# A hybrid transformer block: buffer fills moved to ScalarE, constants in three packs, layer norms in halves, normalised values written straight to the 32-tile buffer

## The diff under test

The constants are concatenated on the host into three arrays and loaded with three transfers; `gamma`, `beta` and `bo` are stored already repeated over the 128 partitions. The input comes in three cuts from two queues. The fills of `kb`, `vp`, `vd`, `vE` and `qb` (`h`) become ScalarE copies, a sixteenth of each in every turn of the first expert loop, after the Gelus. A norm's Newton steps are split in two halves of 16 tiles, with other work between their steps. The normalised groups are written into `h` by VectorE, and the copies on ScalarE go. In the y stage VectorE adds `fh` straight from PSUM and multiplies by gamma; ScalarE normalises in two halves; GpSimd's addition of beta is cut in eight and moved behind the additive scores.

```diff
+PACKS = {"first": ("ident", "before", "head_of", "attr", "WrT"),
+         "second": ("WfT", "rwT", "gamma", "beta", "bo", "iota", "entry_p", "entry_t", "order"),
+         "third": ("WqT", "WqrT", "WkT", "WkrT", "WvT", "WoT", "causal_t", "cosq", "sinq", "cosk", "sink")}
...
+        X_CUTS = ((0, TILES // 4), (TILES // 4, TILES // 2), (TILES // 2, TILES))
...
         def _(sp):
             xt = a["x"].rearrange("(t p) d -> p t d", p=P)
-            for half in range(2):
-                s = slice(half * TILES // 2, (half + 1) * TILES // 2)
-                sp.dma_start(x[:, s, :], xt[:, s, :]).then_inc(x_in[half], 16)
-            for k in C:
-                sp.dma_start(C[k][:], a["c_" + k]).then_inc(const_in, 16)
...
+            for c, (t0, t1) in enumerate(X_CUTS[:2]):
+                sp.dma_start(x[:, t0:t1, :], xt[:, t0:t1, :]).then_inc(x_in[c], 16)
+            sp.wait_ge(x_in[2], 16)
+            for k in ("second", "third"):
+                sp.dma_start(packed[k][:], a["pack_" + k]).then_inc(late_in, 16)
+            sp.dma_start(causal[:], a["c_causal"]).then_inc(late_in, 16)
...
-                    sp.wait_ge(h_kept[r], g + 1)
+                    sp.wait_ge(xn_ready[r], g + 1)
                     sp.dma_start(rows[:, bass.ds(g * GT, GT), :], h[:, bass.ds(g * GT, GT), :]).then_inc(xn_out[r], 16)
...
         def _(pool):
-            pool.memset(kb[:], 0.0).then_inc(fills, 1)
-            pool.memset(vE[:], 1.0).then_inc(fills, 1)
-            pool.memset(vp[:], 0.0).then_inc(fills, 1)
-            pool.memset(vd[:], 0.0).then_inc(fills, 1)
...
-            pool.tensor_tensor(x[:], x[:], beta[:].unsqueeze(1).broadcast_to([P, TILES, D]), ALU.add)\
-                .then_inc(beta_added, 1)
+            pool.wait_ge(late_in, LATE)
+            pool.wait_ge(sr_done, GROUPS + 2)
+            for g in range(GROUPS):
+                x_g = x[:, g * GT:(g + 1) * GT, :]
+                pool.tensor_tensor(x_g, x_g, beta[:].unsqueeze(1).broadcast_to([P, GT, D]), ALU.add).then_inc(beta_added, 1)
...
-                pool.tensor_tensor(hg, hg, fh[:, tile(g), :].broadcast_to([P, GT, D]), ALU.add).then_inc(y_summed, 1)
...
-                pool.tensor_tensor(hg, hg, gamma[:].unsqueeze(1).broadcast_to([P, GT, D]), ALU.mult).then_inc(y_scaled, 1)
...
-            pool.memset(qb, 1.0).then_inc(fills, 1)
...
         def _(act):
+            t0, t1 = X_CUTS[2]
+            act.dma_start(packed["first"][:], a["pack_first"]).then_inc(const_in, 16)
+            act.dma_start(x[:, t0:t1, :], a["x"].rearrange("(t p) d -> p t d", p=P)[:, t0:t1, :]).then_inc(x_in[2], 16)
...
-                if r != 2:
-                    hold(xn_ready[r], g + 1)
-                    act.activation(h[:, bass.ds(g * GT, GT), :].rearrange("p t d -> p (t d)"),
-                                   xn[:, u].rearrange("p t d -> p (t d)"), ACT.Copy).then_inc(h_kept[r], 1)
...
+            def fill(G):
+                for buf, value in ((kb, zeros), (vp, zeros), (vd, zeros), (vE, onesf), (h, onesf)):
+                    dims = " ".join("abcd"[:len(buf.shape) - 1])
+                    v = buf[:].rearrange(f"p {dims} -> p ({dims})")
+                    if buf is h:
+                        v = v.bitcast(BF16)
+                    n = v.shape[1] // SGROUPS
+                    ins = act.activation(v[:, bass.ds(G * n, n)], value[:, 0:1].broadcast_to([P, n]), ACT.Copy)
+                ins.then_inc(fills, 1)
...
+                if r == 1:
+                    act.wait_ge(xn_out[1], 16 * GROUPS)
                 with act.Fori(0, SGROUPS) as G:
                     for c in range(FC):
                         act.wait_ge(h_ready[r], G * FC + (c + 1))
                         act.activation(hid[:, c], bank[1 + c], ACT.Gelu).then_inc(gelu_done[r], 1)
+                    if r == 1:
+                        fill(G)
...
         def _(dve):
+            def make_rstd(ln, half, between=lambda k: None):
+                s = slice(half * TILES // 2, (half + 1) * TILES // 2) if half < 2 else slice(0, TILES)
+                even, odd = stat6[:, s, 0:3], stat6[:, s, 3:6]
+                h0, h1, h2 = (halves[:, k, s] for k in range(3))
+                m, v, q, r, z = mean[:, s], vareps[:, s], root[:, s], rstd[:, s], seed[:, s]
+                ch = newton
+                dve.wait_ge(stat_done, ln * GROUPS + min(half + 1, 2) * HALF)
+                ch.did(dve.tensor_tensor(h0, even[:, :, 1], odd[:, :, 1], ALU.add))
+                ch.did(dve.tensor_tensor(h1, even[:, :, 1], odd[:, :, 1], ALU.subtract))
+                ch.did(dve.tensor_tensor(h2, even[:, :, 2], odd[:, :, 2], ALU.add))
+                between(0)
+                ch.settle()
...
+                for i in range(3):
+                    ch.did(dve.tensor_tensor(q, r, r, ALU.mult))
+                    between(5 + 3 * i)
                     ch.settle()
+                    ch.did(dve.scalar_tensor_tensor(q, q, -0.5, v, ALU.mult, ALU.mult))
+                    between(6 + 3 * i)
                     ch.settle()
+                    ch.did(dve.scalar_tensor_tensor(r, q, 1.5, r, ALU.add, ALU.mult))
+                    between(7 + 3 * i)
                     ch.settle()
...
-            def norm(r, post, lag):
+            def norm(r, post, lag, ln):
                 def body(g, u):
                     if have(g, 0):
-                        if later(g):
-                            dve.wait_ge(xT_ready[r], g + 1)
-                            if r != 2:
-                                dve.wait_ge(h_kept[r], g - 1)
                         for j in range(GT):
                             t = g * GT + j
-                            ins = dve.tensor_scalar(xn[:, u, j, :], flat(x[:, tile(t), :]), mean[:, tile(t)],
+                            ins = dve.tensor_scalar(flat(h[:, tile(t), :]), flat(x[:, tile(t), :]), mean[:, tile(t)],
                                                     rstd[:, tile(t)], ALU.subtract, ALU.mult)
                         ins.then_inc(xn_ready[r], 1)
...
+                def first_groups(k):
+                    if k % 4 == 0:
+                        body(k // 4, k // 4 % 2)
+                make_rstd(ln, 1, first_groups)
...
+            def second_half(k):
+                if k == 0:
+                    dve.wait_ge(x_in[2], 16)
+                tile_stats(x, TILES // 2 + k)
+            make_rstd(LN_X, 0, second_half)
...
+            def y_sum(g):
+                h_g = h[:, bass.ds(g * GT, GT), :]
+                dve.wait_ge(a_pe, 5 + g // GT)
+                row = bank[g // GT][:, g % GT * D:(g % GT + 1) * D]
+                dve.tensor_tensor(h_g, h_g, row.unsqueeze(1).broadcast_to([P, GT, D]), ALU.add).then_inc(y_summed, 1)
...
+            def add_y(g):
                 if have(g, 0):
                     x_g, y_g = (v[:, bass.ds(g * GT, GT), :] for v in (x, h))
+                    dve.wait_ge(y_normed, g + 1)
+                    dve.tensor_tensor(y_g, y_g, gamma[:].unsqueeze(1).broadcast_to([P, GT, D]), ALU.mult)\
+                        .then_inc(y_scaled, 1)
+                if have(g, 1):
+                    x_g, y_g = (v[:, bass.ds((g - 1) * GT, GT), :] for v in (x, h))
+                    dve.wait_ge(y_scaled, g)
                     dve.tensor_tensor(x_g, x_g, y_g, ALU.add).then_inc(y_added, 1)
+                if have(g, 2):
+                    group_stats(g - 2, y_added, g - 1)
...
+            make_rstd(LN_Y, 0, second_y)
+            make_negms(0)
+            y_sum(GROUPS - 1)
+            for t in range(TILES - GT, TILES):
+                y_stats(t)
+            make_rstd(LN_Y, 1)
+            make_negms(1)
+            dve.wait_ge(beta_added, GROUPS)
+            for g in range(GROUPS + 1):
+                add_y(g)
+            make_rstd(LN_1, 0, last_stats)
...
                 if there and s0 == 0:
+                    if isinstance(g0, int) and g0 == GROUPS - 1:
+                        make_rstd(LN_3, 0)
                     add_out(g0)
...
         def _(pe):
-                    ins = pe.transpose(bank[u][:, j * P:(j + 1) * P], xn[:, u, j, :], ident[:])
+                    src = xn[:, u, j, :] if r == 2 else h[:, g * GT + j, :]
+                    ins = pe.transpose(bank[u][:, j * P:(j + 1) * P], src, ident[:])
...
+            pe.wait_ge(late_in, LATE)
             pe.wait_ge(a_dve, 3)
```

More of the change, by code:

```diff
@@ L143, in hybrid_block @@
         bank += [psum(f"bank{k}", 512)[:, :] for k in range(4, 8)]
-        c_shapes = {"ident": P, "before": P, "iota": P, "entry_p": 1, "entry_t": TOPK * TILES, "order": E, "head_of": HA,
-                    "causal_t": P, "cosq": N, "sinq": N, "cosk": N, "sink": N}
-        C = {k: sb("c_" + k, [P, w]) for k, w in c_shapes.items()}
-        causal = sb("causal", [P, P], I32)
[L150 to L155, removed]
+        c_shapes = {"ident": P, "before": P, "head_of": HA, "attr": 1, "WrT": D,
+                    "WfT": D, "rwT": P, "gamma": D, "beta": D, "bo": D, "iota": P, "entry_p": 1, "entry_t": TOPK * TILES,
```

(154 more changed lines are left out.)

89 lines of the change are left out of this document (35 added, 54 removed).

## The computation

```python
def _layernorm(x):  # eps 1e-5
    m = mean(x); v = var(x)
    return (x - m) / sqrt(v + eps)

x = x + attn_a(_layernorm(x))   # additive attention; inside: y = h + fh, layer norm of y, times gamma, plus beta
x = x + ffn(_layernorm(x))      # 8 experts, top 2, entries sorted by expert, FF 512, gelu
x = x + attn_b(_layernorm(x))   # 16 heads, rotary, window 128, out @ Wo.T + bo
x = x + ffn(_layernorm(x))      # the same experts again

def attn_a(h):
    fr = h @ Wr.T
    p = softmax(sl + sr)        # sl is constant along the softmax and drops out
    fh = (p @ fr) @ Wf.T        # one row for each sequence
    y = h + fh
    return (y - mu) * rsqrt(var + eps) * gamma + beta
```

## Where the time went without the edit

| what | before |
|---|---|
| median of 3 runs | 906.44 us (903.45 to 907.54) |
| profiled execution, its own time | 906.87 us |
| span of its trace | 905.0 us |
| PE busy | 633.9 us (70%) |
| GpSimd (POOL) busy | 553.4 us (61%) |
| VectorE (DVE) busy | 481.4 us (53%) |
| ScalarE (ACT) busy | 447.7 us (49%) |
| GpSimd's share of the chain that ended last | 31% |
| TensorE's share of that chain | 23% |

### One profiled run, no edit

The page is one execution under the profiler, slowest core; times in us unless marked ns, Lnnn a source line. Parts: engine busy times, 40 slices in busy tenths (PEclk is TensorE's granted clock), DMA queues, the critical chain, the costliest instruction groups (busy, mean ns, idle before and its releaser), DMA issues.

```text
span 905.0 us, 18856 instructions
## 1 busy us (share of the span) xinstructions
PE 633.9 (70%) x5346; PEld 449.9 (50%) x5346; DVE 481.4 (53%) x1355; ACT 447.7 (49%) x1067; POOL 553.4 (61%) x547
## 2 busy tenths in 40 slices
PE   0850346887876901975999999999766578887750
PEld 0330333565644700543777777777554356655540
DVE  5536874111111137897999999999667111111106
ACT  0513322433333233667999999989443143334314
POOL 7056202677777644687877887778400577777744
PEclk9975575999999955996999999999885699999985
DMA  6000120122232250254333232221020122222216
GB/s 188 0 1 0 42 97 15 44 76 73 76 97 77 67 221 1 71 177 138 100 96 87 84 85 80 84 81 39 1 93 0 36 71 75 75 72 75 76 54 256
DMA packets 51969, 69.67 MB, mean 77 GB/s; under 512 B 8929, under 2 KB 38625, under 8 KB 51169
## 3 DMA queue, kind: packets, MB, share of 16 engines
q1 hardware_dynamic: 43744, 52.50, 18.3%
q0 software_dynamic: 8192, 16.79, 6.1%
HBM read 48.28 MB, written 20.97 MB: 77 GB/s over the span
## 4 chain that ended last, share of the span: by engine, by line
POOL 31%; PE 23%; issue 20%; DVE 9%; DMA 8%; SPq 3%; ACT 2%; POOLq 1%; DVEq 1%; ACTq 0%
POOL sb_results L649 14%; PE bank L1308 8%; POOL sb_results L570 7%; POOL y_dram L576 6%; DMA sb_results<-xn_dram,sb_tcol 5%; PE bank L1278 3%; PE ps_s L1300 2%; PE ps_s L1191 2%; PE ps_s L1287 1%; DMA qk_dram<-sb_results 1%; DMA sb_results<-y_dram 1%; DVE sb_results L1053 1%; PE ps_s L1255 1%; POOL sb_vp L637 1%; DVE sb_x L1079 1%
## 5 line engine op out<-in xcount | busy, mean ns | idle before, releaser
L570 POOL DMA_INDIRECT sb_results<-xn_dram,sb_tcol x128 | 122.7, 958 | 149.6 <-DVE sb_ecol L1032 111.8
L649 POOL TENSOR_TENSOR sb_results<-sb_results,sb_c_causal_t 128x512 f32<-128x512 f32 x128 | 163.6, 1279 | 40.9 <-ACT sb_results L795 39.2
L576 POOL DMA_INDIRECT y_dram<-sb_results,sb_ecol x128 | 125.2, 978 | 58.9 <-issue 37.1
L726 ACT ACTIVATE sb_results<-ps_s 128x512 f32<-128x512 f32 x96 | 57.3, 597 | 208.0 <-PE ps_s L1300 208.0
L801 ACT ACTIVATE sb_results<-ps_s,sb_nm 128x128 f32<-128x128 f32 x512 | 147.6, 386 | 13.2 <-DVE sb_nm L1128 10.8
L1308 PE MATMUL bank<-sb_w2b,sb_results 128*128 128x128 f32 x1024 | 131.3, 291 | 0.0
L1308 PEld LDWEIGHTS bank<-sb_w2b,sb_results 128*128 128x128 f32 x1024 | 129.0, 208 | 1.4 <-issue 1.0
L1048 DVE COPY sb_xs<-ps_s 128x512 f32<-128x512 f32 x32 | 22.1, 692 | 168.5 <-PE ps_s L1287 168.5
L1124 DVE COPY_PREDICATED ps_s<-sb_causal,ps_s 128x256 f32<-128x256 int32 x256 | 97.0, 424 | 11.3 <-PE ps_s L1350 10.3
L1128 DVE TENSOR_REDUCE sb_nm<-ps_s 128x2 f32<-128x256 f32 x256 | 96.0, 417 | 0.0
L1300 PE MATMUL ps_s<-sb_xs,sb_w1b 128*128 128x512 f32 x192 | 92.2, 618 | 1.6 <-DVE sb_xs L1048 1.6
(11 more groups left out here) (164 smaller groups left out, 1066.4 us busy)
## 6 DMA issues: line engine op xcount, KB each, us to landing
sb_h<-qk_dram SPq DMA_DIRECT2D x32, 288.0 KB
sb_kb<-qk_dram SPq DMA_DIRECT2D x288, 32.0 KB
sb_results<-y_dram SPq DMA_DIRECT2D x6, 1024.0 KB, 9.5
qk_dram<-sb_results SPq DMA_DIRECT2D x8, 768.0 KB, 5.4
xn_dram<-sb_h SPq DMA_DIRECT2D x16, 256.0 KB, 2.0
sb_w1b<-in_w SPq DMA_DIRECT2D x16, 256.0 KB, 2.8
sb_w2b<-in_w SPq DMA_DIRECT2D x16, 256.0 KB, 3.3
sb_results<-xn_dram,sb_tcol POOLq DMA_INDIRECT x128, 2.5
```

Source lines behind the costliest of these rows:

```text
L570: pool.indirect_dma_start(xg[:, k, j, :], None, xn_dram[n], bass.IndirectOffsetOnAxis(ap=tcol[:, k, j:j + 1], axis=0))\
L576: pool.indirect_dma_start(y_dram[n], bass.IndirectOffsetOnAxis(ap=ecol[:, k, j:j + 1], axis=0), ys[:, k, j, :], None).then_inc(y_out[r][k] ...
L649: pool.tensor_tensor(pTc[:, s % LANES].rearrange("p (k q) -> p k q", q=P), pT[:, s % LANES].rearrange("p (k q) -> p k q", q=P), C["causal_ ...
```

## Forecast, written ahead of the run

The prediction priced only the serial joints between the long loops, whose work stays: 7.5 + 3 + 2.5 + 3 = 16 us off 906.4, about 890 us, with 882 to 899 for 8 in 10.

## Measured

The kernel now needs 1.5% less time.

The changed kernel takes 893.05 us (median of 4 runs, 889.5 to 895.39) against 906.62 us (median of 4, 903.45 to 907.54): 13.6 us less, ratio 0.9853 with a 95% interval of 0.981 to 0.9897. Its profiled execution took 889.5 us with a span of 887.7 us, the shortest of the four, so the pair of traces differs by 17.3 us where the medians differ by 13.6.

A forecast was written before the change was run, and what follows sets the result against it.

The forecast's parts named there:

- the three places of the gain: Serial joints priced: before the first normalised group, softmax to first expert block, and ahead of the second expert block.
- the start: VectorE's first normalised group, held until the last constants at 23.02, comes at about 15.5 with packed transfers: minus 7.5 us.
- the softmax: Scaling of the softmax weights, 4.31 us beside GpSimd's long beta addition, waits about one piece once cut in eight: minus 3.
- the y stage: Sums from PSUM start about 2.5 us earlier, but VectorE runs three passes; next normalisation only 2 to 3 us sooner.
- the second expert block: Ahead of its norm, half of VectorE's Newton steps move earlier and first groups slip between the rest: minus 3 us.
- The stage behind it should keep its pace: The additive stage after the first normalised group was expected to run no slower than before.
- The way to the other side: Fills between Gelus delay TensorE's second products over 1 us in 16 turns, ending near 910 us; slower had chance 0.05.

## Afterwards

### Why the prediction was right, and where it missed

890 us were forecast, with 882 to 899; 893.05 were measured. The direction and the three places of the gain were right. One reason was incomplete, one step failed, and three sizes were off. That the sum came this close is in part luck, as the misses cancel: by the traces the start with the stage behind it gave 6.9 us where 7.5 were forecast, the softmax 3.2 for 3, the y stage 4.8 for 2.5 and the second expert block 1.9 for 3.

**The start: the place right, the reason half.** The forecast read that the first normalised group waited for the last of the constants, and had it come at about 15.5 instead of 23.29. It came at 14.55, and this is the main cause of the result: 8.74 us, the largest single gain. But the forecast gave it to the packed transfers, and said of the fills only that they lie in ScalarE's idle time. Two gates stood side by side. With the constants in separate transfers again, 26 of them and all waited for, the group came at 19.04 and the kernel took 897.04 us. With the fills as memsets on GpSimd again and the constants packed, it came at 20.78 and the kernel took 898.43 us, since one tensor_scalar of the Newton chain waited 6.35 us until the memsets were done. With both undone it came at 20.78 too, and the kernel took 897.18 us, 4.1 us more than with the change. So packing alone, as the forecast told it, leaves the group at 20.78. Of the 6.23 us from there to 14.55, the fills' move alone gives 1.74 (19.04), and the other 4.49 are had only by both moves. What remains, 23.29 to 20.78, belongs to the halves, the input's cuts and queues and the straight order together; no run separates these. The row that should have warned stood in the trace of the kernel before, in VectorE's timeline: a tensor_scalar over 32 columns that took 2.82 us, where its neighbours took 0.2, while memsets ran.

```profile
13.75 2.82 DVE L843 TENSOR_SCALAR sb_mean<-sb_halves 128x32 f32<-128x32 f32 x1
```

In that kernel the delay was hidden, as VectorE then still waited 3.71 us for the constants.

The Trainium skill, "SBUF — State Buffer", section "SBUF: two separate sides", says that VectorE in a two-port mode and GpSimd lock a shared pair of ports for a whole instruction, and that the loser blocks. The trace agrees for the scaling of the weights beside one long addition of beta (7.49 us, ending 0.28 us after it), though no row shows VectorE's mode; behind back-to-back memsets the wait was longer than one instruction.

**"The stage behind it should keep its pace": this step failed.** The additive stage took 28.52 us instead of 26.68, so 1.84 of the 8.74 us went back. The chain that ended last shows where: in the changed kernel it runs through ScalarE's table load (the row with `ACT L660`) and later through VectorE's fourth group (`DVE sb_h L886`).

```profile
14.61 1.94 PE bank L1259 x2
16.55 1.06 PE ps_s L1253 x4
17.68 1.17 ACT L660
18.97 0.61 ACT sb_xnT L660
19.62 2.09 PE ps_s L1273 x2
21.82 0.61 ACT sb_leaky L669
22.45 0.69 DVE sb_leaky L928
23.85 1.04 DVE sb_h L886 x4
25.02 0.63 PE ps_s L1253 x4
```

In the chain of the kernel before, TensorE ran through its transposes (the middle row) to the end of the product without such a gap:

```profile
23.64 1.94 PE bank L1197 x2
25.58 1.90 PE ps_s L1191 x8
27.48 1.99 PE ps_s L1211 x2
```

The fourth group is late because it and the Newton steps ahead of it stand behind the `leaky` operation in VectorE's list of instructions, and that operation waited 3.08 us for ScalarE. With all Newton steps ahead of the groups the stage took 27.51 us, so the interleaving costs 1.0 us of pace there. It still gains: in that kernel the first group came 2.99 us later and the stage ended 1.98 us later. The kernel took 897.12 us, but its fastest run, 895.25, lies among the changed kernel's. Before, ScalarE's table load stood ahead of the first copy into `h`, which needed no transpose; that copy is gone from ScalarE, and the load now starts only when the first transposes are done. This is the row in ScalarE's timeline before, and then the changed kernel's:

```profile
24.59 1.28 ACT L669 ACT_TABLE_LOAD   x1 [24.59 <-DVE sb_xn L876]
```

```profile
17.68 1.28 ACT L660 ACT_TABLE_LOAD   x1 [16.27 <-PE ps_s L1253]
```

Whether this is the rest of the loss, 0.83 us, was not tried. With the Newton steps ahead of the groups the load stood in the same place, and the first product started 4.31 us after the first group, against 4.09 before the change: 0.22 us of the 0.83 show there.

**Softmax: right.** Minus 3 was forecast for the scaling of the weights; it went from 4.31 to 1.16 us. With beta in one piece at the new place it took 7.49 us and the kernel 900.17 us. The scaling waits for the running GpSimd operation, and the cut makes that wait short.

**The y stage: mis-sized.** "2 to 3 us" was forecast for the way to the first expert block's norm; from the reduction of the context row to its first group the stage took 41.57 us before and 36.75 after, 4.82 less. The sums began 1.17 us after the start of the product that feeds them, where they had begun 4.21 us after it (3.04 gained, against 2.5 forecast). About 0.3 of that is the clock: over this product TensorE's granted clock was 1.00 in the changed kernel's trace (the upper level, 2.4 GHz, throughout) and 0.61 before (in part at the lower, 1.2 GHz); in the kernel with constants and fills both undone it was 0.61 too, and the sums began 1.50 us after the start. The gamma product's move, the item of this stage with the most doubt, is a small part: with it back on GpSimd the first group came 1.0 us later and the kernel's median was 893.24 us, which is no change. The rest is read from the timeline and not isolated: half the groups were normalised before VectorE was done with its statistics, so its three passes began at once at 70.10.

**The second expert block: right at the first group, too high behind it.** Minus 3 was forecast. The first group came 3.31 us closer to the attention's last addition, but 1.44 us went back before the first gather, in the same interleaved form. Net 1.9 us, 49.22 from that addition to the gather against 51.09. The gain is the interleaving's: with all Newton steps ahead of the groups it was 51.10 again, while the kernels that keep the interleaving took 49.1 to 49.9.

**The way to the other side did not open.** The fills between the Gelus were to delay the turns by over 1 us each. They take about 2.3 us of a ScalarE that then still waits (3.86 us ahead of the next Gelu in a steady turn), and the turns are 10.2 us as before. The loop lost 1.1 us of lead, all of it between the first gather and the first scatter (20.44 us against 19.35); the fills are not shown to be its cause, as that piece took 19.17 us in another kernel with them and 20.56 with the memsets on GpSimd.

Two things stay open. Between the first expert block's last scatter and the attention's last addition 0.8 us of lead was lost; kernels with the same work there took 333.0 to 336.5 us, so this is no more than the spread of single traces. And the last loop gained 2.4 us (170.71 us from its first gather to its last scatter, against 173.08) at a higher granted clock, 0.96 over that stretch against 0.89. The clock alone does not explain it: the kernel with constants and fills both undone took 170.18 us there at 0.91.

### What to carry to other kernels

When a small operation in a chain takes ten times its neighbours' time, look at what GpSimd runs at that moment; moving or cutting that work can be worth as much as shortening the wait that the profile names (here 6.23 and 4.49 us of the first group's time, each with the other in place). Two waits that run side by side hide each other: removing the named one alone shows the other, so undo them singly and together. Slipping other work between dependent steps fills an in-order queue, and puts whatever that work waits for in front of the next step; price both.

### What the runs showed of the hardware that was not expected

VectorE's tensor_scalar did not get in between GpSimd memsets that were issued back to back: it waited 6.35 us, from shortly before the end of the first (issued at 10.07, the memset's end at 10.61) through three more. Between the eight pieces of the beta addition, each about 1.26 us, the scaling of the weights did get in, and took 1.16 us with its wait. A tensor_tensor over 16 columns ran beside a memset at its usual 0.18 us, but beside GpSimd's product with gamma, a tensor_tensor itself, one took 1.23 us and ended with it.
